# Four buffers instead of two for the streamed taps, dt and du, and earlier weight loads, in a selective-scan block on eight cores

**Profile.** The page is one execution under the profiler, slowest core; times in us unless marked ns, Lnnn a source line. Parts: engine busy times, 40 slices in busy tenths (PEclk is TensorE's granted clock), DMA queues, the critical chain, the costliest instruction groups (busy, mean ns, idle before and its releaser), DMA issues.

```text
span 5751.7 us, 52036 instructions; the slowest of 8 cores (5716.9 to 5751.7 us)
## 1 busy us (share of the span) xinstructions
PE 3242.1 (56%) x10704; PEld 1194.3 (21%) x10704; DVE 4831.8 (84%) x2906; ACT 2822.9 (49%) x4137; POOL 3329.2 (58%) x1604
## 2 busy tenths in 40 slices
PE   2563465553455565656646556565665655733488
PEld 1220121210121221212212122221221221200133
DVE  0119979889989899999998988999999999999633
ACT  3544656554655554444465665444444344444322
POOL 2106756667766666666676666666666666677500
PEclk9775576675576688877857667887877877855699
DMA  5653656641344454444434444444444444422244
GB/s 83 144 114 99 86 114 116 110 118 48 73 93 105 82 128 101 106 109 109 113 79 95 102 89 126 104 114 108 101 110 109 100 126 99 114 61 51 73 148 153
DMA packets 310388, 590.94 MB, mean 103 GB/s; under 512 B 60672, under 2 KB 118144, under 8 KB 309440
## 3 DMA queue, kind: packets, MB, share of 16 engines
q1 hardware_dynamic: 308800, 570.83, 41.2%
q0 software_dynamic: 1280, 16.78, 2.7%
HBM read 519.35 MB, written 101.73 MB: 108 GB/s over the span
## 4 chain that ended last, share of the span: by engine, by line
DVE 40%; issue 19%; PE 15%; DMA 12%; ACT 10%; SPq 2%; POOL 1%; DVEq 1%; ACTq 0%; POOLq 0%
DVE hb L1168 31%; DVE wb L1150 6%; ACT pa L951 5%; PE pg L571 3%; PE pg L644 3%; DMA kdb<-g_kd 2%; PE pg L597 2%; DMA wst<-g_op 2%; DMA g_du<-ba 2%; PE pg L614 1%; DMA wst<-g_bcw 1%; PE pg L657 1%; DMA wst<-g_dn 1%; ACT cy L956 1%; PE pg L584 1%
## 5 line engine op out<-in xcount | busy, mean ns | idle before, releaser
L1260 POOL TENSOR_TENSOR mb<-hb,bcl 128x1024 bf16<-128x1024 f32 x1536 | 3264.1, 2126 | 1976.2 <-DVE wb L1150 1573.1
L951 ACT ACTIVATE pa<-dtr,cols 128x1024 f32<-128x1024 f32 x1536 | 1713.2, 1116 | 1957.6 <-DVE hb L1168 1947.5
L680 PE MATMUL py<-mb,sel 128*128 128x512 bf16 x3072 | 1190.9, 496 | 1427.1 <-POOL mb L1260 1341.3
L1168 DVE TENSOR_TENSOR_SCAN hb<-pa,wb 128x1024 f32<-128x1024 f32 x768 | 1710.9, 2269 | 147.7 <-ACT cy L956 145.8
L1168 DVE TENSOR_TENSOR_SCAN hb<-pa,cy,wb 128x1024 f32<-128x1024 f32 x768 | 1760.6, 2330 | 59.4 <-ACT pa L951 57.6
L1150 DVE TENSOR_TENSOR wb<-dur,bcl 128x3072 bf16<-128x3072 bf16 x512 | 937.2, 1831 | 13.0 <-DMA dur<-g_du 13.0
L680 PEld LDWEIGHTS py<-mb,sel 128*128 128x128 bf16 x3072 | 272.3, 105 | 2273.0 <-issue 2151.2
L644 PE MATMUL pg<-ba,wst 128*128 128x512 bf16 x2048 | 564.8, 432 | 265.6 <-DVE fa L1089 178.4
L597 PE MATMUL pg<-ba,wst 128*128 128x512 bf16 x1280 | 345.7, 422 | 161.9 <-DMA wst<-g_bcw 79.2
L644 PEld LDWEIGHTS pg<-ba,wst 128*128 128x128 bf16 x2048 | 209.9, 107 | 613.2 <-issue 457.2
L571 PE MATMUL pg<-fa,kdb 128*128 128x512 f32 x512 | 253.2, 645 | 147.2 <-DMA kdb<-g_kd 147.2
(11 more groups left out here) (101 smaller groups left out, 2419.3 us busy)
## 6 DMA issues: line engine op xcount, KB each, us to landing
dtr<-g_dt SPq DMA_DIRECT2D x256, 512.0 KB
dur<-g_du SPq DMA_DIRECT2D x256, 256.0 KB
wst<-g_gu SPq DMA_DIRECT2D x128, 512.0 KB, 7.7
wst<-g_dn SPq DMA_DIRECT2D x64, 512.0 KB, 9.6
wst<-g_bcw SPq DMA_DIRECT2D x96, 256.0 KB, 6.7
fa<-x SPq DMA_DIRECT2D x32, 512.0 KB, 9.2
g_xn<-fa SPq DMA_DIRECT2D x32, 512.0 KB, 16.1
kdb<-g_kd SPq DMA_DIRECT2D x64, 256.0 KB, 3.0
```

Source lines behind the costliest of these rows:

```text
L680: i = t.matmul(out=sl(py, hf * 512, 512), lhsT=sl(sel, d8 * 128, 128), rhs=sl(mb, (J % 4) * TN + hf * 512, 512), start=first, stop=last, s ...
L951: a.activation(out=sl(pa, (J % 2) * TN, TN), in_=sl(dtr, (dd % 3) * TN, TN), func=AF.Exp, scale=col(C_A + ti)).then_inc(s["exp"], 1)
L1168: v.tensor_tensor_scan(out=sl(hb, (J % 3) * TN, TN), data0=sl(pa, (J % 2) * TN, TN), data1=sl(wb, (g % 2) * 3072 + (j % 3) * TN, TN), init ...
L1260: g.tensor_tensor(out=sl(mb, (J % 4) * TN, TN), in0=sl(hb, (J % 3) * TN, TN), in1=sl(bcl, ((c % 2) * 12 + 6 + ti) * TN, TN), op=ALU.mult). ...
```

**Starting point.**

| | before |
|---|---|
| median (3 runs) | 5728.29 us (5728.07 to 5729.09) |
| the profiled execution | 5753.35 us, span of its slowest core 5751.7 us |
| spans of the 8 cores | 5716.9 to 5751.7 us |
| granted TensorE clock, by core | 0.735 to 0.741 of full speed |
| busy, share of the span | VectorE 84%, GpSimd 58%, TensorE 56%, ScalarE 49% |
| share of the chain that ended last | VectorE 40%, issue 19%, TensorE 15%, DMA 12%, ScalarE 10% |

**Reference program.**

```python
xn = layernorm(x)                                   # x: 16 x 2048 x 1024
u  = rmsnorm(xn, norm1_w)
uc = causal_depthwise_conv(u, dw_kernel, K=4) + dw_bias
uc = uc @ pw_w.T + pw_b                             # 16 heads of 64
dt_x, Bx, Cx = split(uc_heads @ x_proj_w.T)         # 64, 48, 48
dt = softplus(dt_x @ dt_proj_w.T + dt_proj_b)
def step(h, inp):                                   # over 2048 steps of time
    a_bar = jnp.exp(dt_t[..., None] * A[None, :, None, :])
    h = a_bar * h + (dt_t * u_t)[..., None] * b_t[:, :, None, :]
    y_t = jnp.einsum('bhds,bhs->bhd', h, c_t)
x1  = xn + y @ out_proj_w.T
s   = x1 + (silu(h2 @ gate_w.T) * (h2 @ up_w.T)) @ down_w.T     # h2 = rmsnorm(x1)
out = x + s * silu(quantized_linear(xn, weight) + bias)
```

**Patch.** The taps of the convolution get four buffers: the two of the tile kdb and two more in a free stretch of the arena fa. The dt and du tiles on their way to memory get four each, with a semaphore for every buffer. Weight loads are put two slots sooner (taps: the first four up to six slots sooner), the first four loads of the output product stand ahead of the arena wait of an out stage, and in an out stage the first store stands behind the seventh pair of down and gate weights where it stood behind the sixth. What is computed stays the same.

```diff
@@ -140,6 +140,15 @@
     X_, VN, QF, VT, XS = 0, 2048, 3072, 4096, 9248
     SA, SR, DTS, XH = 0, 1024, 2048, 4096
     VW = 516
+    KD2 = 8224
+
+    def tap(o):
+        return (sl(kdb, (o % 2) * 512, 512) if o % 4 < 2
+                else FA(KD2 + (o % 2) * 512))
+
+    def tap_k(o, k):
+        return (sl(kdb, (o % 2) * 512 + k * 128, 128) if o % 4 < 2
+                else FA(KD2 + (o % 2) * 512 + k * 128, 128))
     R0 = 11264
     QB, XQS, UC, XHB, DUS = 0, 1024, 2048, 6144, 10240
 
@@ -204,9 +213,9 @@
         all_done(e, Q0[("F", n - 1)] + NPROD["F"])
 
     def dt_stored(e, n):
-        for i in range(2):
-            e.wait_ge(s["dt_st%d" % i], 64 * n)
-            e.wait_ge(s["du_st%d" % i], 64 * n)
+        for i in range(4):
+            e.wait_ge(s["dt_st%d" % i], 32 * n)
+            e.wait_ge(s["du_st%d" % i], 32 * n)
 
 
     def q_load(q, k, src, c0, n):
@@ -264,6 +273,7 @@
     def q_front(q, u):
         b, t0 = u // 4, (u % 4) * TS
         ph = ("F", u)
+        w0 = W0[ph]
         c, o0 = u // 2, (u % 2) * TS
         yield -8
         q.wait_ge(s["mm"], Q0[ph])
@@ -311,25 +321,24 @@
         if u == 0:
             q_taps(q)
         for o in range(8):
-            yield 46 + o
-            if o >= 2:
-                q.wait_ge(s["mm"], Q0[ph] + 24 + o - 1)
-            else:
-                q.wait_ge(s["kd_st%d" % (1 - o)], 64)
-                q.wait_ge(s["kd_st%d" % o], 64)
-            q.dma_start(out=sl(kdb, (o % 2) * 512, 512), in_=g_kd[o]
-                        ).then_inc(s["kd_ld%d" % (o % 2)], 16)
+            yield 40 + (o if o < 4 else o + 4)
+            if o >= 4:
+                q.wait_ge(s["mm"], Q0[ph] + 24 + o - 3)
+            if u == 0 and o == 0:
+                q.wait_ge(s["kd_st0"], 64)
+                q.wait_ge(s["kd_st1"], 64)
+            q.dma_start(out=tap(o), in_=g_kd[o]
+                        ).then_inc(s["kd_ld%d" % (o % 4)], 16)
         if u == 0:
             q_expand(q)
-        w0 = W0[ph]
-        for o in range(8):
-            yield 58 + o
+        for o in range(8):
+            yield 56 + o
             if u == 0 and o == 0:
                 q.wait_ge(s["pw_cast"], 16 * 8)
             q_load(q, w0 + o, g_pw[o], 0, 1024)
         for k in range(20):
             kind, i = mixed(k)
-            yield 71 + k
+            yield 69 + k
             if u == 0 and k == 0:
                 q.wait_ge(s["ew_st"], 16 * 20)
             q_load(q, w0 + 8 + k, g_dtw[i] if kind == "dt" else g_bcw[i],
@@ -344,19 +353,24 @@
         q.wait_ge(s["dt"], n + 1)
         q.dma_start(out=AP(g_dt.tensor, (c * 8 + j) * 128 * TN + o0,
                            [[TN, 128], [1, TS]]),
-                    in_=FA(DTS + (j % 2) * 512)
-                    ).then_inc(s["dt_st%d" % (j % 2)], 16)
+                    in_=FA(DTS + (j % 4) * 512)
+                    ).then_inc(s["dt_st%d" % (j % 4)], 16)
         q.wait_ge(s["du"], n + 1)
         q.dma_start(out=AP(g_du.tensor, (c * 8 + j) * 128 * TN + o0,
                            [[TN, 128], [1, TS]]),
-                    in_=BA(DUS + (j % 2) * 512)
-                    ).then_inc(s["du_st%d" % (j % 2)], 16)
+                    in_=BA(DUS + (j % 4) * 512)
+                    ).then_inc(s["du_st%d" % (j % 4)], 16)
 
     def q_out(q, u):
         b, t0 = u // 4, (u % 4) * TS
         c, o0 = u // 2, (u % 2) * TS
         ph = ("O", u)
         w0 = W0[ph]
+        yield -12
+        if u == 0:
+            q.wait_ge(s["op_cast"], 16 * 8)
+        for o in range(4):
+            q_load(q, w0 + o, g_op[o], 0, 1024)
         yield -8
         uf = n_before("F", ph)
         q.wait_ge(s["mm"], Q0[ph])
@@ -371,7 +385,6 @@
             q.wait_ge(s["o_st0"], 64 * u)
             q.wait_ge(s["o_st1"], 64 * u)
         else:
-            q.wait_ge(s["op_cast"], 16 * 8)
             q.wait_ge(s["gu_cast"], 16 * 16)
             q.wait_ge(s["dn_cast"], 16 * 8)
         q.dma_start(out=BA(Y_, 4096).rearrange("p (a b) -> p a b", a=8),
@@ -379,8 +392,9 @@
                            [[TN, 128], [128 * TN, 8], [1, TS]])
                     ).then_inc(s["y_ld"], 16)
         for o in range(8):
-            yield o - 2
-            q_load(q, w0 + o, g_op[o], 0, 1024)
+            yield o - 4
+            if o >= 4:
+                q_load(q, w0 + o, g_op[o], 0, 1024)
             if o >= 2:
                 done(q, Q0[ph] + o - 2)
             q.dma_start(out=FA(A2 + (o % 2) * 512), in_=g_xn[u, o]
@@ -395,7 +409,7 @@
                                         [[0, 128], [1, TS]])
                     ).then_inc(s["xsc_ld"], 16)
         for o in range(16):
-            yield MD + 5 * o // 2 - 6
+            yield MD + 5 * o // 2 - 8
             q_load(q, w0 + 8 + o, g_gu[o], 0, 2048)
         for o in range(2):
             done(q, Q0[ph] + 6 + o)
@@ -403,12 +417,12 @@
                         in_=xT_in[b, o * 128:(o + 1) * 128, t0:t0 + TS]
                         ).then_inc(s["xt_ld%d" % o], 16)
         for o in range(8):
-            yield DN + 7 * o // 2 - 3
+            yield DN + 7 * o // 2 - 5
             q_load(q, w0 + 24 + 2 * o, g_dn[o], 0, 2048)
             q_load(q, w0 + 25 + 2 * o, g_fq[o], 0, 1024)
-            if o >= 5:
-                q_out_store(q, u, b, t0, o - 5)
-        for o in range(3, 8):
+            if o >= 6:
+                q_out_store(q, u, b, t0, o - 6)
+        for o in range(2, 8):
             yield DN + 7 * o // 2 + 13
             q_out_store(q, u, b, t0, o)
 
@@ -565,11 +579,11 @@
                 t.wait_ge(s["halo"], 2 * u + 1)
                 done(t, q0 + 20)
                 done(t, q0 + 21)
-            t.wait_ge(s["kd_ld%d" % (o % 2)], 16 * (4 * u + o // 2 + 1))
+            t.wait_ge(s["kd_ld%d" % (o % 4)], 16 * (2 * u + o // 4 + 1))
             t_free(t, q)
             for k in range(4):
                 ins = t.matmul(out=bank(q),
-                               lhsT=sl(kdb, (o % 2) * 512 + k * 128, 128),
+                               lhsT=tap_k(o, k),
                                rhs=FA(VT + o * VW + k), start=(k == 0),
                                stop=(k == 3))
             ins.then_inc(s["mm"], 1)
@@ -1056,16 +1070,16 @@
             n = 8 * u + j
             yield 77 + 2 * j, True
             v.wait_ge(s["sp"], 3 * n + 3)
-            if j >= 2:
-                v.wait_ge(s["dt_st%d" % (j % 2)], 16 * (n // 2))
-                v.wait_ge(s["du_st%d" % (j % 2)], 16 * (n // 2))
-            v.tensor_tensor(out=FA(DTS + (j % 2) * 512),
+            if j >= 4:
+                v.wait_ge(s["dt_st%d" % (j % 4)], 16 * (n // 4))
+                v.wait_ge(s["du_st%d" % (j % 4)], 16 * (n // 4))
+            v.tensor_tensor(out=FA(DTS + (j % 4) * 512),
                             in0=FA(SA + (j % 2) * 512),
                             in1=FA(SR + (j % 2) * 512), op=ALU.add
                             ).then_inc(s["dt"], 1)
             v.wait_ge(s["dt"], n + 1)
-            v.tensor_tensor(out=BA(DUS + (j % 2) * 512),
-                            in0=FA(DTS + (j % 2) * 512), in1=FA(XH + j * 512),
+            v.tensor_tensor(out=BA(DUS + (j % 4) * 512),
+                            in0=FA(DTS + (j % 4) * 512), in1=FA(XH + j * 512),
                             op=ALU.mult).then_inc(s["du"], 1)
 
     def v_out(v, u):
@@ -1279,7 +1293,7 @@
         "xq_st halo xh sp dt du y_ld xn_ld0 xn_ld1 sq sq_mm rms h2 th "
         "xq_ld xsc_ld zt og xt_ld0 xt_ld1 o_add o_st0 o_st1 rdt0 rdt1 rdt2 "
         "rdu0 rdu1 rdu2 exp w scan cy m ymm y_ev y_st xsc_st0 xsc_st1 dt_st0 "
-        "dt_st1 du_st0 du_st1 kd kd_ld0 kd_ld1 kd_st0 kd_st1 "
+        "dt_st1 dt_st2 dt_st3 du_st0 du_st1 du_st2 du_st3 kd kd_ld0 kd_ld1 kd_ld2 kd_ld3 kd_st0 kd_st1 "
     ).split()
     with contextlib.ExitStack() as stack:
         s = {n: stack.enter_context(nc.semaphore(n)) for n in names}
```

**Estimate beforehand.** VectorE's scans, waiting for ScalarE behind late TensorE products, were taken to bound the loop. Gains of 80 us for scans, 45 us for du and some 10 us outside, less 20 us, make 115 us: 5613 us, range 5535 to 5685 us.

**After the run.** The edit saved 1.4% of the run time.

| | before | after |
|---|---|---|
| median of the runs | 5728.69 us (4 runs, 5728.07 to 5756.37) | 5660.38 us (4 runs, 5635.07 to 5671.03) |
| ratio, 95% interval | | 0.9863 [0.9816, 0.991] |
| the profiled execution, its slowest core | 5753.35 us, span 5751.7 us | 5669.76 us, span 5668.2 us |
| first scan, mean of 8 cores | 420.7 us | 413.3 us |
| loop, first scan to the end of the last, mean of 8 cores | 4977.1 us | 4877.0 us |

The account below looks back on a forecast made before the run.

Parts of the forecast that it names:

- VectorE sets the pace: In the loop, VectorE's scans idle 205 us for ScalarE, held in program order behind dense products that come late because TensorE waits 294 us.
- 80 us for the scans' waits: In the loop, of VectorE's 205 us waiting for ScalarE, 61% would be 125 us; 80 us counted as gain.
- 45 us for du: Front stages in the loop: four buffers remove VectorE's wait for du stores, 75.9 us over the span; 45 us counted.
- 20 us given back: Loss of 20 us from later first output stores and SyncE being held longer at its waits.
- 10 us of gain: Ahead of and behind the loop together, some 10 us were to be gained.
- 61% of TensorE's waits for taps and weights: In the loop, 179 of TensorE's 294 us of waits for taps and weights were to go.
- two thirds were to go: TensorE's 190 us of waits for weights in the loop: loads get four slots of lead instead of two, removing two thirds.
- half was to go: TensorE's 104 us of waits for taps: only half goes, as first taps still follow the stage's last quantized store.
- the convolution's own products, too slow for their slots: They were to keep ScalarE waiting in the loop, so 80 us was counted for the scans, not 125 us.
- The chance of 0.88 for faster: Chance given to the changed kernel being faster, beside 0.06 for the same and 0.06 for slower.
- The feared way to the other side: SyncE, blocked until TensorE frees a slot, issues replicated dt, du and stage loads late; scans wait, near 5760 us; slower: 0.06.

**Why the prediction was right in its direction and too large in its size.**

The forecast was 5613 us with a range of 5535 to 5685 us; the kernel took 5660.38 us, 68 us less than before where 115 us were forecast.

The main cause of the measured outcome: the weight loads, and the dt and du stores that stand behind them in SyncE's program, are issued two slots, some 6 us, sooner. With the earlier loads alone (those of the output stages, and the later output stores, included) and no buffer added, the scan loop was 88 us shorter, of the 100 us (4977.1 to 4877.0 us) of the whole change, and the median 72.6 us lower (5748.59 to 5675.96 us). Four buffers for dt and du alone gave 33.5 us of loop, four tap buffers alone 8.3 us. These add up to 130 us and not to 100, since the buffers and the earlier stores end the same wait. How much of the 88 us belongs to the loads and how much to the stores was not run apart; of VectorE's idle time the scans' waits lost 54 us in that run, and the wait for du stores 45 us.

- That VectorE sets the pace and is held by ScalarE, which waits in program order for late dense products, was right. Its busy time stayed (4831.8 to 4824.8 us), the scans' waits for ScalarE fell from 205 to 142 us, and 80 of the 100 us came in the six front stages, where ScalarE is the busier (61% of the time, against 45% in the out stages, slowest core before).
- The sum put 80 us for the scans' waits, 45 us for du and 20 us given back, 105 us, mostly on the loop, and the loop gave 100 us. What was wrong lies outside the loop, where 10 us of gain were forecast, and inside it in how the 100 us came about.
- That 61% of TensorE's waits for taps and weights would go (179 of 294 us) came out at 62% (to 113 us), by luck: two misses cancelled. Of the 190 us for weights two thirds were to go and five sixths went (32 us in two rows were left); of the 104 us for taps half was to go and 23 us went.
- That 80 us of the 205 us for which the scans wait would come back was too much: it was 63 us. The forecast had cut it from 125 to 80 us because the convolution's own products, too slow for their slots, were to keep ScalarE waiting. That reason was wrong: with the first taps in time as well, the scans' waits fell to 65 us. The late taps held ScalarE, and in these traces a wait for taps cost the scans more than one for weights: with the weight loads moved alone, TensorE waited 161 us less for weights and 11 us less for taps, and the scans 54 us less; with the first taps moved on top of the change, TensorE waited 74 us less for taps and the scans 76 us less.
- That the removed du wait adds 45 us held in size (45.2 us in the loop, then no row) and not in its cause. The buffers were not needed for it: it went away as well with the weight loads moved and two buffers kept, since a store of dt and du follows a weight load in SyncE's program and moved with it. Alone, the buffers gave 33.5 us; beside the earlier loads little is left for them, since the loads alone reach 88 of the 100 us.
- That half of the wait for taps would stay, because the first taps follow the last quantized store in SyncE's program, whatever their slot number says, was right in its cause and too hopeful in its size: 81 of 104 us stayed, in six waits, one for each front stage. How much that left behind shows with those four loads moved ahead of the last stores: the wait was 6.5 us and the loop another 88 us shorter (4789.2 us; the kernel took 5557.0 us, 0.9701 of before).
- That the stages outside the loop give 10 us was wrong for the part behind it. On cores whose clock was not lowered there it took 334 to 337 us before and 339 to 347 us after; with the out stages put back as they were, 335 to 341 us, so the out part costs there some 9 us. The first output weights, now loaded ahead, end one wait of TensorE (27.4 us), and y, the scans' output, loaded behind them, makes another (32.7 us); the first output store, one pair of weights later, makes the last additions wait 20.2 us instead of 4.7 us for xT, their slice of the input, while their wait for the last products fell from 65.2 to 53.6 us (one core, both stages). VectorE's first wait in these stages grew from 95.7 to 102.9 us, so that by these rows about 7 of the 9 us come at their head and about 4 at their end; apart the two were not run. The 20 us put down as given back were for these later stores above all: in the loop they cost 11.6 us of waits for xT, and took the place of 15.9 us for products.
- The clock of TensorE, which the forecast had not counted, took more. In the profiled execution after, cores 6 and 7 ran the part behind the loop at a granted 0.74 to 0.87 by window, mostly 0.81, and took 384 and 379 us for it. Core 4 of the same die took 346 us there and still ended at 5660.5 us, as its first scan had come at 427.2 us and its loop took 4887.6 us (core 0 of the other die: 415.5 and 4877.8 us). Ahead of the loop, from 300 to 400 us, it had a granted 0.73 with TensorE busy 82.0 us (247 products), where core 0 had 0.88 and was busy 78.9 us (285 products). The slowest core of that die took 5668.2 us where the slowest of the other, at 0.742 to 0.744 over the span, took 5639.9 us: 28 us, of which not every part is shown to be the clock's. The change is not needed for it: with the buffers of dt and du alone, and with the taps alone, whose out stages are those of before, two and four cores took 370 to 387 us behind the loop as well, and in nine of 19 runs of the kernel before a die had a mean granted clock under 0.73.

The sum by parts, on the mean of the eight cores: the first scan comes 7.4 us sooner, the loop is 100.1 us shorter and the part behind it 18.5 us longer, together 89.0 us. On the die whose clock was not lowered, the first scan comes at 411.8 us, the loop takes 4873.6 us and the part behind it 344.0 us, together 104 us under the mean of all cores before (420.7, 4977.1 and 335.3 us). That is near the forecast 115 us, but the execution before that it is held against was 24.7 us over the median of its kernel. By medians, the run with all cores at one clock came 94 us under the kernel before (5635.07 us, against 5728.69 us), and the median of the four runs, three of them with a die at a lower clock, 68 us. So of the 47 us missed about 25 us go with the clock. Of the other 21 us, by the profiled executions, some 12 us lie outside the loop (10 us of gain forecast; 7 us won ahead of it and 9 us lost behind it) and 5 us in it. Where the first scan's 7 us come from is not settled: with the out stages alone put back it came at 424.3 us, on another chip.

The chance of 0.88 for faster was too high if faster is to mean by 2%: the forecast itself stood at 2.0%, and the measured ratio is 0.9863 [0.9816, 0.991], surely below 1 but the same time by that line, which had been given 0.06.

The feared way to the other side, that SyncE, held at its waits, issues the copies of dt and du for the scans late and the time ends near 5760 us, did not come: VectorE's row for du copies has one wait, 14.3 us after and 13.0 us before, at the start of the loop.

**What to carry to other kernels.**

When one engine issues all transfers in program order, as SyncE does here, look at what stands ahead of a load in the program, not at the slot number written beside it: the first tap load kept its place behind a store, and moving it ahead made the loop 88 us shorter. Two remedies for a wait (here four buffers for du, 33.5 us alone, and stores issued earlier with the loads, which ended the same wait) are not two gains; make each alone before adding them up. Nor is a microsecond of one engine's waiting worth the same everywhere: 74 us less for taps gave the scans 76 us, 161 us less for weights (and 11 us for taps) gave them 54 us, in the traces of the slowest cores. And a gain in the loop is worth its full length only if the parts around it keep theirs: behind the loop 9 us were lost.

**What the runs showed of the hardware that was not expected.**

In some executions two neighbouring cores (2 and 3, or 6 and 7, and at times two pairs) get a granted clock near 0.81 for TensorE through dense stages, while others have 1.00: 0.81 is neither of the two levels of 1.2 and 2.4 GHz. The median product of 379 ns then takes 437 ns:

```profile
L658 PE MATMUL pg<-ba,wst x512: 376/379/631, 5337.3 to 5569.9; 128*128 128x512 bf16 x171
```

```profile
L658 PE MATMUL pg<-ba,wst x501: 376/437/631, 5342.3 to 5599.5; 128*128 128x512 bf16 x167
```

The first is core 3, the second core 6, in the stages behind the loop of the execution after (shortest, median and longest in ns). Cores of one die had dense products at the same time there: between 5410 and 5470 us TensorE was busy 58.5 us of 60 on core 4, at a granted 1.00, and 59.3 us on core 6, at 0.81. The Trainium skill, page "TensorE: Matmul & The Clock Gate", Part 1, tells of a third clock state, 13/16 of full speed, under dense products on several cores of a die, and has it take the whole die. The trace agrees with the level, 0.81; it does not agree with the whole die, since core 4 had 1.00 where core 6 of its die had 0.81.
